# GpSimd subtracts the maxima from the scores in the steps of 5 to 10 key positions of the short attention

## The diff under test

In steps s = 4 to 9 VectorE takes only the maxima; GpSimd waits for them and subtracts. A new semaphore counts the maxima. Because the maxima have one buffer, VectorE's next maxima wait for the subtraction that GpSimd makes of the step before. The other ten steps stay on VectorE. Both feed-forward halves run this code. GpSimd does its six subtractions ahead of the scatter in its program.

```diff
--- before.py
+++ after.py
@@ -530,7 +530,13 @@
 
             BATCH = [(0, 12), (12, 20), (20, 24), (24, 28), (28, 32)]
             BATCHES = len(BATCH)
-            factored = sm("factored")
+            factored, maximal = sm("factored"), sm("maximal")
+            BY_POOL = range(4, 10)
+
+            def subtract_maxima(engine, s):
+                n = s + 1
+                engine.tensor_tensor(sc[s % 4][:, :, 0:n, :], sc[s % 4][:, :, 0:n, :], bcast(mx[:, :, :], 2, n),
+                                     ALU.subtract).then_inc(centred, 1)
             shift2 = tiny[3]
             ln2_own, choice_own, placed = sm("ln2_own"), sm("choice_own"), sm("placed")
             z2_ready, picked_ready, rows_ps, rows_copied, scattered, gap, gap_exp = (sm(n) for n in (
@@ -594,10 +600,13 @@
                 def centre(s):
                     n = s + 1
                     dve.wait_ge(sc_ready, first[s] + n_groups[s])
-                    chain(dve.tensor_reduce(mx[:, :, :], sc[s % 4][:, :, 0:n, :].rearrange("p a t h -> p a h t"),
-                                            AX.X, ALU.max))
-                    dve.tensor_tensor(sc[s % 4][:, :, 0:n, :], sc[s % 4][:, :, 0:n, :], bcast(mx[:, :, :], 2, n),
-                                      ALU.subtract).then_inc(centred, 1)
+                    if s - 1 in BY_POOL:
+                        dve.wait_ge(centred, s)
+                    dve.tensor_reduce(mx[:, :, :], sc[s % 4][:, :, 0:n, :].rearrange("p a t h -> p a h t"),
+                                      AX.X, ALU.max).then_inc(maximal, 1)
+                    if s not in BY_POOL:
+                        dve.wait_ge(maximal, s + 1)
+                        subtract_maxima(dve, s)
 
                 def normalise(s):
                     n = s + 1
@@ -752,6 +761,9 @@
                 rank(BATCHES - 1)
 
             def route_gpsimd(pool):
+                for s in BY_POOL:
+                    pool.wait_ge(maximal, s + 1)
+                    subtract_maxima(pool, s)
                 pool.wait_ge(queue_clean[half], 16)
                 for m in range(BATCHES):
                     pool.wait_ge(placed, m + 1)
```

## The program it belongs to

```python
scores = jnp.einsum('sbhd,tbhd->bhst', q, k) / jnp.sqrt(jnp.float32(HEAD_DIM))
causal = jnp.tril(jnp.ones((S, S), bool))
attn = jax.nn.softmax(jnp.where(causal[None, None], scores, NEG), axis=-1)
attn_out = jnp.einsum('bhst,tbhd->sbhd', attn, v).reshape(S, B, H)
...
x = x + 0.5 * ffn(layernorm(x))
x = x + attention(layernorm(x))
x = x + 0.5 * ffn(layernorm(x))
```

## Baseline

| | us |
|---|---|
| median of 3 runs | 1100.94 (1099.69 to 1101.25) |
| profiled execution, its own time | 1102.07 |
| its span | 1100.3 |
| VectorE (DVE) busy | 799.3 (73%) |
| TensorE (PE) busy | 852.8 (78%) |
| ScalarE (ACT) busy | 428.2 (39%) |
| GpSimd (POOL) busy | 441.4 (40%) |

### Its profile

The page is one execution under the profiler, slowest core; times in us unless marked ns, Lnnn a source line. Parts: engine busy times, 40 slices in busy tenths (PEclk is TensorE's granted clock), DMA queues, the critical chain, the costliest instruction groups (busy, mean ns, idle before and its releaser), DMA issues. The chain is left out here.

```text
span 1100.3 us, 22037 instructions
## 1 busy us (share of the span) xinstructions
PE 852.8 (78%) x6765; PEld 656.3 (60%) x6765; DVE 799.3 (73%) x2464; ACT 428.2 (39%) x802; POOL 441.4 (40%) x502
## 2 busy tenths in 40 slices
PE   5876656459999956789999999687666644999990
PEld 3444445349999924466666666354444543999990
DVE  6589999625556687788888887568999972555564
ACT  4543432212222255745555556474343221222220
POOL 2000677745554512433333334100057773555451
PEclk9788787679999977889999999797977666999996
DMA  9699011023323142722121110000001102332226
GB/s 199 93 249 253 23 38 54 21 59 92 105 68 80 53 153 72 216 61 61 60 59 51 48 57 24 2 0 1 1 23 38 46 17 54 93 88 73 70 68 229
DMA packets 116882, 83.95 MB, mean 76 GB/s; under 512 B 18286, under 2 KB 106070, under 8 KB 115280
## 3 DMA queue, kind: packets, MB, share of 16 engines
q1 hardware_dynamic: 104736, 66.35, 24.2%
q0 software_dynamic: 9216, 12.40, 3.5%
q10 hardware_dynamic: 2864, 4.40, 1.1%
HBM read 42.74 MB, written 46.73 MB: 81 GB/s over the span
## 5 line engine op out<-in xcount | busy, mean ns | idle before, releaser
L762 POOL DMA_INDIRECT queue<-Z,put_at x128 | 168.6, 1317 | 269.6 <-issue 142.8
L1020 POOL DMA_INDIRECT answers<-prodQ,answer_at x160 | 156.0, 975 | 164.0 <-DVE prodQ L993 117.5
L952 ACT ACTIVATE prodQ<-pair 128x1024 f32<-128x1024 f32 x80 | 81.9, 1023 | 253.0 <-PE pair L914 253.0
L914 PE MATMUL pair<-prodQ 128*128 128x256 f32 x640 | 155.2, 386 | 2.8 <-DVE prodQ L961 2.8
L1193 DVE TENSOR_REDUCE kT<-bank 128x3 f32<-128x384 f32 x256 | 134.9, 552 | 29.5 <-PE bank L1185 21.6
L924 PE MATMUL bank<-prodQ 128*128 128x128 f32 x1280 | 155.7, 275 | 0.0
L924 PEld LDWEIGHTS bank<-prodQ 128*128 128x128 f32 x1280 | 149.2, 192 | 0.1
L961 DVE TENSOR_SCALAR prodQ<-bank,lnp 128x256 f32<-128x256 f32 x80 | 43.5, 544 | 130.2 <-PE bank L903 130.2
L1541 POOL TENSOR_SCALAR_AFFINE_SELECT prodV<-prodV 128x512 f32<-128x512 f32 x128 | 81.5, 637 | 141.0 <-ACT prodV L1666 140.8
L914 PEld LDWEIGHTS pair<-prodQ 128*128 128x128 f32 x640 | 117.7, 194 | 17.3 <-DVE prodQ L961 2.1
L1666 ACT ACTIVATE prodV<-pair 128x768 f32<-128x768 f32 x128 | 103.4, 810 | 56.1 <-PE pair L1568 55.6
(11 more groups left out here) (228 smaller groups left out, 1710.2 us busy)
## 6 DMA issues: line engine op xcount, KB each, us to landing
queue<-blank SPq DMA_DIRECT2D x2, 5280.0 KB, 36.7
prodQ<-queue SPq DMA_DIRECT2D x80, 132.0 KB, 2.5
answers<-blank SPq DMA_DIRECT2D x2, 4096.0 KB, 29.9
prodQ<-in_L_ffn_moe_w_dram SPq DMA_DIRECT2D x32, 256.0 KB, 3.1
prodQ<-q_parts SPq DMA_DIRECT2D x33, 128.0 KB
V<-answers SPq DMA_DIRECT2D x16, 256.0 KB, 6.9
prodQ<-k_parts SPq DMA_DIRECT2D x22, 128.0 KB
answers<-prodQ,answer_at POOLq DMA_INDIRECT x160, 2.2
```

The source lines that it names most:

```text
L762: pool.indirect_dma_start(queue, bass.IndirectOffsetOnAxis(ap=put_at[:, j, k:k + 1], axis=0), Z2[:, j, :], None, bounds_check=E * CAP - 1, ...
L914: ins = pe.matmul(st_ps[b][:, :, :].rearrange("p a c -> p (a c)")[:, f * CH:(f + 1) * CH], w1s[u][:, f * P:(f + 1) * P], xeT[b], start=Tru ...
L952: act.activation(hidden[q % 2].rearrange("p a b -> p (a b)"), st_ps[q % 2][:, :, :].rearrange("p a c -> p (a c)"), ACT.Gelu).then_inc(h_re ...
L1020: pool.indirect_dma_start(answers, bass.IndirectOffsetOnAxis(ap=answer_at[q % NCH][:, a:a + 1], axis=0), ye[q % 2][:, a * D:(a + 1) * D], ...
```

## A guess before measuring

VectorE was taken to set the pace from five keys on; its 4.5 to 5.4 us of freed time, all on the path, with GpSimd's subtraction mostly hidden, gave 1096.3 us, range 1094.8 to 1100.2 us.

## On the chip

Change in run time: -0.38%.

The changed kernel takes 1095.87 us (median of 7 runs, 1094.70 to 1098.24) against 1100.13 us before: a ratio of 0.9962, 95% interval 0.9951 to 0.9974, so 4.3 us faster (2.9 to 5.4 us). The profiled execution took 1095.87 us, its span is 1094.2 us. The profiled execution of before took 1102.07 us, 1.9 us over its own median, so the two spans differ by more than the medians do.

The account below looks back on a forecast made before the run.

Parts of the forecast that it names:

- The size of the freed time: VectorE, six steps of each feed-forward half: removing the subtraction saves 2.3 to 2.7 us per half, 4.5 to 5.4 us together.
- The upper bound of 5.4 us: Both feed-forward halves: VectorE's saving at 2.7 us each, if the product overlaps the maxima's end by 0.08 us.
- the lower one: Both feed-forward halves: VectorE's saving of 4.5 us, from about 2.3 us in the first half, without that overlap.
- GpSimd's part: Six steps per half: GpSimd's subtraction takes 0.5 to 0.8 us, probably after the product; exponential perhaps 1 to 2 us later.
- The way to a slower kernel: GpSimd waits out VectorE's long next product; maxima wait about 1.5 us in 12 steps, 1114 us; chance of slower 0.07.

## Afterwards

### Why the prediction was right, and what it left out

**Main cause.** The kernel became 4.3 us faster (2.9 to 5.4 us) because VectorE, which runs without idle time through the steps of 5 to 10 keys, no longer makes twelve subtractions. In the traces the six steps take 47.36 instead of 50.16 us in the first feed-forward half and 47.37 instead of 50.02 us in the second: 2.80 + 2.65 = 5.45 us. With the change in one half only, that half alone has this gain, and the medians are 2.2 and 2.8 us under the kernel before. With a subtraction of the same shape put back on VectorE, beside that of GpSimd, the gain is gone and the kernel takes 1107.68 us. What this shows outright is the gain within the six steps. The whole program is less clear: with the subtraction left out on both engines the six steps are as short (47.32 and 47.33 us), yet the medians of 1098.69 and 1098.29 us lie only 1.5 and 1.9 us under the kernel before. In the traces the difference lies in stages that no edit touches; that GpSimd's subtraction in itself makes those faster isn't excluded.

**The size of the freed time was right, at its upper end.** The prediction took 2.3 us per half from the distances between maxima, subtraction and product, and 2.7 us if the product also overlaps the end of the maxima. It does: at 5 keys the product starts at 65.05 us, 0.07 us before the maxima that began at 64.69 us end. The upper bound of 5.4 us is what the traces show. The forecast of 1096.3 us had used the lower one.

**GpSimd's part was hidden, as forecast.** The prediction expected the subtraction on GpSimd to wait out the value product on VectorE, then take 0.5 to 0.8 us, and the exponential to come 1 to 2 us later without cost. GpSimd's record ends 0.38 us after the product's end at 5 keys and 0.72 us after it at 10; the estimate was a little high at the small end. The exponential of ten keys came 1.33 us later (2.57 instead of 1.24 us after the maxima's start); at 5 keys it came 2.2 us after that start in both kernels. With no subtraction at all the six steps take 47.32 and 47.33 us, the same to within 0.1 us. ScalarE waited for GpSimd only at ten keys, and its result is read a step later.

The Trainium skill, page "SBUF — State Buffer", section "SBUF: two separate sides", says that VectorE operations with two SBUF inputs and GpSimd operations that read SBUF share a port pair under an exclusive lock, and whichever starts first holds it for the whole instruction. The trace agrees: of 0.77 us of GpSimd record at 5 keys, the 0.38 us behind the product are about the work itself. By the Trainium skill, page "GPSIMD Engine Reference", section "3.1 Elementwise — side-by-side cycle accounting", an elementwise operation with two inputs takes about 2.6 cycles per element, which at its 1.2 GHz is an estimated 0.69 us for 320 elements; the trace shows 0.72 us.

**The way to a slower kernel didn't come about.** The prediction named one: GpSimd shut out until after VectorE's long query-key product, with 1.5 us lost per step and 1114 us in the end. GpSimd got in right after the shorter value product, while VectorE summed for the normalising with one input: at ten keys it ended at 102.23 us, before the next two-input operation at 102.49 us. At 5 keys it ended at 65.98 us, and the operation that it might have met began at 66.29 us.

**What the prediction left out.** It carried the freed time to the end undiminished. Behind the shortened first half, the stage of the routed experts started with TensorE at 0.50 of its clock for about 9 us instead of 3, and GpSimd's first scatter of answers began 12.71 us after TensorE's first expert product instead of 10.28 us: 2.4 us given back. All five traces with a shortened first half show this and none of the three others does; behind the second half it appeared once in eight traces. The traces also differ where no edit reaches: the start up to the first changed step took 67.26 us in the trace of before and 64.65 to 66.19 us in the others. The medians of programs with equal six-step times differ as well: 1095.87 and 1096.82 us for the change in two sets of timed runs, 1098.69 and 1098.29 us for the kernel without a subtraction, whose executions also had the lower mean granted clock (0.8748 against 0.8775). In the kernel before, executions at a mean clock 0.012 lower took 3.5 us more, which makes that an estimated half of the difference; the rest, and what the timed executions lose on average behind the first half, stays open. The median of 1095.87 us stands near the forecast of 1096.3 us with these effects in it, which the forecast hadn't weighed. The mechanism was right, and that the total came so close is in part luck: a larger gain in the six steps and a loss behind them offset each other.

### What to carry to other kernels

Moving an elementwise operation to an idle, slower engine paid here because the engine that it left has no idle time and the result is read late. The gain is what the distance between the starts of its neighbours loses: 0.35 us at 5 keys and 0.52 us at 10, close to the 0.33 and 0.49 us that the subtraction had taken on VectorE. The slower engine's own duration, here up to 1.78 us, cost nothing. With GpSimd, look at which VectorE operation runs when it is released: here it arrived 0.16 us after a long product had begun and waited, at no cost; where it arrived during a short operation instead (a subtraction put back on VectorE), it went ahead of the product and held VectorE up by 0.33 to 0.66 us each time. A gain of a few microseconds upstream can be changed by how late TensorE's clock rises after the next idle stretch, so compare stage by stage before believing the total.

### What the runs showed of the hardware that wasn't expected

- The waiting between VectorE and GpSimd goes both ways, and it lengthens the records without showing as idle time. GpSimd behind a product: 0.77 and 1.78 us of record for about 0.38 and 0.72 us of work. VectorE behind GpSimd: products of 0.88 and 1.88 us instead of 0.55 and 1.22 us, 6.2 us over twelve steps, with a subtraction put back on VectorE ahead of them.
- VectorE's reductions and reciprocals, with one input, ran beside GpSimd's subtraction at their usual length (0.65 us for 288 elements, before and after).
- After 18 us of idle time, TensorE's clock came back to full speed 3 to 4 us after the first expert product in some traces and over 9 us after it in others; the same eight products took 1.99 us at the one level and 3.78 us at the other.
